# VectorE's subtractions, casts, one-hots and a few additions within SBUF issued as scalar_tensor_tensor

**Trace summary.** The page is one execution under the profiler, slowest core; times in us unless marked ns, Lnnn a source line. Parts: engine busy times, 40 slices in busy tenths (PEclk is TensorE's granted clock), DMA queues, the critical chain, the costliest instruction groups (busy, mean ns, idle before and its releaser), DMA issues.

```text
span 362.2 us, 6820 instructions
## 1 busy us (share of the span) xinstructions
PE 343.3 (95%) x2429; PEld 306.5 (85%) x2429; DVE 232.1 (64%) x436; ACT 193.9 (54%) x456; POOL 196.1 (54%) x172
## 2 busy tenths in 40 slices
PE   8999999999999899989878999989999999799996
PEld 8889898679888699978767699969999898799884
DVE  3999987734485612488898881355448757879700
ACT  4999548637993222273066991258156752457300
POOL 4899266125897330116136997069056970659910
PEclk9999999989999999999999999999999999899999
DMA  7970240029967250000039966145223660312000
GB/s 241 339 243 1 49 134 2 0 66 294 381 204 171 51 118 0 2 0 2 0 107 307 345 194 197 48 148 162 71 67 116 200 213 20 111 49 76 1 29 29
DMA packets 24403, 43.33 MB, mean 120 GB/s; under 512 B 3634, under 2 KB 3634, under 8 KB 24370
## 3 DMA queue, kind: packets, MB, share of 16 engines
q1 hardware_dynamic: 24082, 42.85, 37.9%
q10 hardware_dynamic: 288, 0.05, 0.1%
HBM read 42.37 MB, written 0.52 MB: 118 GB/s over the span
## 4 chain that ended last, share of the span: by engine, by line
PE 83%; DVE 9%; ACT 2%; issue 2%; DMA 1%; POOL 1%; SPq 1%; POOLq 0%; DVEq 0%
PE bank L542 15%; PE bank L529 10%; PE bank L549 7%; PE bank L533 5%; PE bank L824 4%; PE bank L836 4%; PE bank L514 4%; PE bank L838 3%; PE bank L803 3%; PE bank L692 3%; PE bank L520 2%; PE bank L519 2%; PE bank L518 2%; PE bank L715 2%; PE bank L609 2%
## 5 line engine op out<-in xcount | busy, mean ns | idle before, releaser
L1936 POOL TENSOR_TENSOR wl<-wraw,wh 128x512 fp32r<-128x512 f32 x123 | 166.0, 1350 | 71.1 <-ACT wh L1644 62.4
L1644 ACT CAST wh<-wraw 128x512 fp32r<-128x512 f32 (+1 forms) x136 | 78.3, 626 | 16.0 <-PE bank L533 5.2
L542 PE MATMUL bank<-XT,wh 128*128 128x256 f32 x208 | 52.2, 289 | 1.2 <-POOL wl L1936 1.2
L542 PE MATMUL bank<-XT,wl 128*128 128x256 f32 x208 | 51.3, 284 | 0.0
L542 PEld LDWEIGHTS bank<-XT,wh 128*128 128x128 f32 x208 | 40.2, 193 | 1.7 <-issue 1.0
L542 PEld LDWEIGHTS bank<-XT,wl 128*128 128x128 f32 x208 | 40.2, 193 | 0.0
L1926 POOL TENSOR_TENSOR rstd<-ve,half 128x1 f32<-128x1 f32 x14 | 8.5, 608 | 52.8 <-DVE ve L1101 52.7
L1720 ACT ACTIVATE PR<-bank,nmax 128x256 f32<-128x256 f32 (+1 forms) x64 | 29.4, 475 | 3.1 <-DVE nmax L1260 2.8
L1267 DVE COPY PT<-bank 128x512 f32<-128x512 f32 (+1 forms) x32 | 20.2, 650 | 16.3 <-PE bank L824 16.3
L549 PE MATMUL bank<-XT,wh 128*128 128x256 f32 x208 | 28.8, 283 | 0.0
L549 PEld LDWEIGHTS bank<-XT,wh 128*128 128x128 f32 x208 | 26.6, 191 | 0.0
(11 more groups left out here) (295 smaller groups left out, 784.3 us busy)
## 6 DMA issues: line engine op xcount, KB each, us to landing
wraw<-in_weights SPq DMA_DIRECT2D x88, 256.0 KB, 3.6
wraw<-in_sp_w SPq DMA_DIRECT2D x22, 256.0 KB, 4.5
wraw<-in_ffn_w SPq DMA_DIRECT2D x20, 256.0 KB, 5.8
wraw<-in_tm_w SPq DMA_DIRECT2D x16, 256.0 KB, 6.5
rslot<-in_rows SPq DMA_DIRECT2D x9, 256.0 KB, 6.7
X<-in_x SPq DMA_DIRECT2D x2, 256.0 KB, 3.2
router_w<-in_routers SPq DMA_DIRECT2D x1, 512.0 KB
out<-ZN SPq DMA_DIRECT2D x2, 256.0 KB, 2.0
```

Source lines behind the costliest of these rows:

```text
L542: mm(ps[:, f * N:(f + 1) * N], part[:, token(2 * (j % 2) + f)], src[0][:, c, :], start=begin, stop=False, skip_group_check=True)
L1644: s.copy(parts(k)[0], raw(k, choice)).then_inc(high_done, 1)
L1936: g.tensor_tensor(lo, raw(k, choice), hi.bitcast(F32), ALU.subtract).then_inc(low_done[0], 1)
```

**Starting point.**

| | before |
|---|---|
| median of 3 runs | 365.28 us (364.56 to 366.42) |
| the profiled execution | 363.99 us, span 362.2 us |
| TensorE busy (PE) | 343.3 us, 95% |
| VectorE busy (DVE) | 232.1 us, 64%, 436 instructions |
| ScalarE busy (ACT) | 193.9 us, 54% |
| GpSimd busy (POOL) | 196.1 us, 54% |
| chain that ended last | PE 83%, DVE 9%, ACT 2%, issue 2%, DMA 1%, POOL 1% |

**Task.**

```
xn = layernorm(x)
x = x + gnn0(xn, edges, W, b) + linear_attention(xn, Wq, Wk, Wv, Wp)   # elu(.) + 1 feature map
x = x + attention(layernorm(x), expert chosen by a router)
xn = layernorm(x)
x = x + gnn1(xn, edges, edge_weight) + performer(xn, Wq, Wk, Wv, Wo, omega)
h = layernorm(x)                                                       # and now the last stage
s = spatial_expert(h_s); t = temporal_expert(h_t)                      # chosen by a router
x = x + cross_attention(s, t)
x = x + (gelu(ln(x) @ w1.T + b1) @ w2.T + b2)                          # 512 -> 2048 -> 512
```

**Change tried.** Instructions of VectorE whose tensors all lie in SBUF are written as `scalar_tensor_tensor`, which computes (in0 op0 scalar) op1 in1. A subtraction becomes (whole x 1.0) - high; a rounding copy becomes max(g x 1.0, g); the min with 0 becomes min(min(x, 0), x); a weighted one-hot takes its weight as a broadcast tensor in place of a second pointer scalar. The values and the order of the instructions are the same. Copies, casts and one-operand forms thereby get a second tensor that is read from SBUF. Instructions that read a bank are left as they are.

```diff
+            def minus(dst, whole, high):
+                return v.scalar_tensor_tensor(dst, whole, 1.0, high.bitcast(F32), ALU.mult, ALU.subtract)
...
@@ weighted_hots
-                        last = v.tensor_scalar(h[:, c, 2 + i, :], iota16[:, :], edge_f[:, 1, e:e + 1],
-                                               ewr[:, i, e:e + 1].bitcast(F32), ALU.is_equal, ALU.mult)
+                        last = v.scalar_tensor_tensor(h[:, c, 2 + i, :], iota16[:, :], edge_f[:, 1, e:e + 1],
+                                                      ewr[:, i, e:e + 1].bitcast(F32).broadcast_to([P, N]),
+                                                      ALU.is_equal, ALU.mult)
@@ weight_low
-                        v.tensor_tensor(lo, raw(k), hi.bitcast(F32), ALU.subtract).then_inc(low_done[1], 1)
+                        minus(lo, raw(k), hi).then_inc(low_done[1], 1)
@@ elu_in
-                v.tensor_scalar(PT[:, u, :], PR[:, u, :], 0.0, None, ALU.min).then_inc(phi_in, 1)
+                v.scalar_tensor_tensor(PT[:, u, :], PR[:, u, :], 0.0, PR[:, u, :], ALU.min, ALU.min).then_inc(phi_in, 1)
@@ query_low
-                v.tensor_tensor(chunks(QR[1], j), chunks(Q, j), chunks(QR[0], j).bitcast(F32), ALU.subtract)\
-                    .then_inc(q_low, 1)
+                minus(chunks(QR[1], j), chunks(Q, j), chunks(QR[0], j)).then_inc(q_low, 1)
@@ low_of
-                return v.tensor_tensor(chunks(pair[1], j), whole, chunks(pair[0], j).bitcast(F32), ALU.subtract)
+                return minus(chunks(pair[1], j), whole, chunks(pair[0], j))
@@ the body: bias rows and residuals
-                last = v.tensor_tensor(XN[:, t, :], XN[:, t, :], row_there("cr_o"), ALU.add)
+                last = v.scalar_tensor_tensor(XN[:, t, :], XN[:, t, :], 1.0, row_there("cr_o"), ALU.mult, ALU.add)
...
-                link(v.tensor_tensor(X[:, :, :], X[:, :, :], other, ALU.add))
+                link(v.scalar_tensor_tensor(X[:, :, :], X[:, :, :], 1.0, other, ALU.mult, ALU.add))
@@ the body: the MLP
-                link(v.tensor_copy(chunks(G[0], j), gf[j % 4]))
-                v.tensor_tensor(chunks(G[1], j), gf[j % 4], chunks(G[0], j).bitcast(F32), ALU.subtract)\
-                    .then_inc(split_low, 1)
+                link(v.scalar_tensor_tensor(chunks(G[0], j), gf[j % 4], 1.0, gf[j % 4], ALU.mult, ALU.max))
+                minus(chunks(G[1], j), gf[j % 4], chunks(G[0], j)).then_inc(split_low, 1)
```

**Outcome.** The changed kernel takes 372.32 us (median of 4 runs, 369.93 to 373.39) against 365.19 us before. The prediction was 365.7 us and its range ended at 368.2 us.

The account below looks back on a forecast made before the run. TensorE was taken to bound the kernel where the change acts, with VectorE beside it in a little slack. Only the one-hots' 0.4 us was added to 365.3 us, giving 365.7 us, range 363.9 to 368.2.

Parts of the forecast that it names:

- The four minima lose 1.0 us, which the slack mostly takes up: Elu minima on VectorE: about 0.26 us lost each, 1.0 us in all, mostly taken up by VectorE's slack beside TensorE.
- The 0.59 us of waiting at 30.1 us: While the weighted one-hots are built: VectorE still waited 0.59 us for TensorE, taken as a little slack.
- The new form does not get around GpSimd; the subtractions cost what they cost now: VectorE's subtractions: unchanged cost alone and beside GpSimd; an existing scalar_tensor_tensor took 1.60 us behind GpSimd, 0.68 us alone.
- The one-hots may be held by GpSimd's one-hots too; 2 us, of which 0.4 us reaches TensorE: The 28 weighted one-hots, 20 to 48 us: perhaps 2 us on VectorE, about 0.4 us of it reaching TensorE.
- In the MLP +0.15 us per contended cast, 0.9 us for GpSimd against 1.4 us of slack: MLP: six contended casts add 0.9 us for VectorE, at most that for GpSimd; 1.4 us slack, nothing reaches the end.
- The other side that was named: GpSimd held up less, subtractions around 195 to 200 us and weights' low parts some 3 us earlier: 362.5 us; faster 0.10.
- The risk named beside it: The one-hots put VectorE behind: 368 us; chance of slower by over 0.5%: 0.24.

**Why the prediction was wrong: slack was read at one point and spent at another.**

**The main cause.** The elu minima, and to a lesser part the weighted one-hots, made VectorE late in the first 50 us, where it was already busy 17.00 of 18.00 us. Its last group of weighted one-hots then ran beside GpSimd's subtractions, and TensorE waited for it. The four minima lost the faster form (0.43 to 0.69 us each where GpSimd is not in the way, 1.06 us in all). In the new form alone they made the kernel slower by a ratio of 1.0085 (1.0052 to 1.0118). The whole change but for them gave 1.0048 (1.0009 to 1.0086), against 1.018 (1.0144 to 1.0217) with them. With both the minima and the weighted one-hots put back, all other new forms left 1.0015 (0.9979 to 1.0051). The one-hots count for less: with them alone put back the ratio was still 1.0156 (1.011 to 1.0203), which is not told apart from that of the whole change. The ratios of the parts, minima 0.85%, one-hots 0.32% and the rest 0.15%, make 1.3%, and together they cost 1.8%. With intervals of 0.25 to 0.4 points on each side of these numbers, that difference is not resolved.

**How 1 us became 7.** In the trace of the changed kernel VectorE starts the last group of weighted one-hots at 46.02 us, before at 43.32 us. On the way its two low parts of the weight mix_q, which had passed in 1.30 us, met GpSimd's subtractions and took 3.31 us. At the last group GpSimd had begun its own four low parts 0.4 us earlier, at 45.65 us, so the two engines took turns and the group took 7.31 us in place of 3.79. TensorE, with nothing else in its order, waited 4.5 us. Behind that the granted clock was 0.50 from 54 to 58 us. The stage ended 7.3 us late: 4.5 us of wait, and 2.8 us more, most of it at the lower clock. Two one-hots of 0.4 us each added to the kernel before, in the old form, brought the same wait without any new form: the group took 6.71 us, TensorE waited 2.3 us, and the ratio was 1.0068 (1.0035 to 1.0102). So lateness is enough for the wait.

How much of the measured 1.8% is this stall is not shown. With GpSimd's four low parts held back until the group was done, the group took 3.25 us, TensorE's wait for it was gone and the stage ended 5.5 us earlier in the trace. Yet the ratio was 1.0153 (1.0136 to 1.017), and its interval overlaps that of the whole change.

**"The four minima lose 1.0 us, which the slack mostly takes up."** The size was right, the slack was not. The 0.59 us of waiting at 30.1 us was read as slack for the stage. What counted was the margin at the last group: it ended at 47.1 us and TensorE took it up at 48.5 us, 1.4 us. With the minima alone in the new form the group started 0.9 us later and ended 3.9 us later, since it then ran beside GpSimd, and TensorE waited 2.5 us for it. This is the step that failed.

**"The new form does not get around GpSimd; the subtractions cost what they cost now."** Right of the form, but the sum had nothing for subtractions that come late and meet GpSimd for the first time, as the two of mix_q did (3.31 us in place of 1.30). In the MLP a subtraction beside GpSimd takes 1.67 us in either form, alone 0.69 us. The Trainium skill, in "SBUF — State Buffer", section "Who interferes with whom", says that a VectorE instruction with two SBUF inputs contends with a GpSimd instruction that reads SBUF, and that the one that starts first decides who is blocked. By that rule, the trace agrees: 1.60 us for an instruction of 0.68 us.

**"The one-hots may be held by GpSimd's one-hots too; 2 us, of which 0.4 us reaches TensorE."** Right in kind, with a term left out. With the new form in the one-hots alone, four of the eight in the second group, each begun within 0.1 us after one of GpSimd's one-hots, took 0.70 us where the free ones took 0.47 us, about 0.9 us in all; one more met the end of a GpSimd subtraction and took 1.41 us. In the kernel before the same ones took 0.40 to 0.53 us beside GpSimd's, and the one that met the subtraction 1.28 us. What was left out was their own length, 0.47 to 0.48 us in place of some 0.40, by estimate 2 us over all 28. With this form in the one-hots alone the kernel's ratio was 1.0032 (1.0007 to 1.0057), which is 1.2 us (2.0 us between the medians). VectorE was 1.4 us late at the last group, less than the 2 us forecast, and the effect was about three times the 0.4 us.

**"In the MLP +0.15 us per contended cast, 0.9 us for GpSimd against 1.4 us of slack."** Mis-sized. A rounding copy beside GpSimd took 1.78 us in place of 1.52, +0.26 us. GpSimd's sixteen low parts took 26.5 us in place of 24.65, +1.9 us, more than the slack. TensorE waited 0.4 us, and the MLP grew by 0.8 us: 53.48 against 52.67 us in two traces with a like stretch of lower clock, and 52.65 us in the changed kernel against 51.81 us in the kernel before with 0.8 us of work added to VectorE, both at full clock. The stretches have to be alike for this: in the kernel before with the one-hots alone changed, whose MLP is the old one, the MLP took 53.31 us with such a stretch later in it (0.62 from 314 to 318.5 us). The part of the 0.8 us beyond TensorE's wait of 0.4 us was not followed up. It doesn't show in the difference of the two traced executions, since the kernel before had the lower clock there and the changed one had not.

**The lower clock was left out altogether.** Two kernels with nearly the same wait show what it adds. With the minima alone in the new form TensorE waited 2.5 us for the last group, the mean granted clock from 50 to 54 us was 0.62, and the stage ended 4.1 us late. With 0.8 us of work added to VectorE instead it waited 2.3 us, the clock stayed at 1.00, and the stage ended 2.3 us late. TensorE took the group up at 51.1 us in the one and at 50.8 us in the other. So the lower clock cost some 1.5 us there, by an estimate from these numbers (1.8 us between the ends less 0.3 us between the starts), and such a wait does not always bring it.

The other 2.2 us of the traced difference lie between 76 and 184 us. There the granted clock was 0.50 from 174.7 to 176.7 us in the changed kernel, and 1.00 in the same work before, about 1 us; and a weight of the first attention (from in_ffn_w) came later from HBM, with 6.4 us of its transfer on the chain that ended last, another 1.1 us. The kernel before had a stretch at 0.50 too, from about 75 to 78 us, but it cost nothing that can be seen: the changed kernel, at 1.00 in the same work, was 7.3 us behind both ahead of it and after it.

In the trace of the changed kernel with GpSimd held back, 1.8 us of the 4.0 us over the kernel before lie in the first stage, about 1.4 us in a stretch with the clock at 0.50, and 0.8 us in the MLP. What the longer, untraced executions add is left open.

**The other side that was named**, that the new form holds GpSimd up less and so makes the kernel faster, did not occur. With the new form in the one-hots alone GpSimd's four one-hots beside VectorE's took 4.02 us in place of 4.44, but one of its subtractions was held for 3.26 us in place of 1.29, and in the MLP its low parts took longer. The risk named beside it, one-hots that put VectorE behind at 368 us, was the right place at too low a price, and with the smaller of the two sources named.

**What to carry to other kernels.**

Where an engine is busy nearly all of a stage, ask at which instruction another engine will take up its result, and measure the margin there; a wait seen earlier in the stage is not that margin. A tensor_scalar or copy in fp32 within SBUF that gets a second tensor goes from 0.43 to 0.69 us for 128x512, even if nothing else changes. A short delay can slide a group of VectorE instructions behind the start of GpSimd's work on SBUF and multiply its length, so look at what the delayed group will run beside, at who starts first, and at the form of its instructions.

**What the runs showed of the hardware that was not expected.**

VectorE and GpSimd don't share fairly, and both the order of starts and the form decide. Eight scalar_tensor_tensor one-hots in a row that began 1.1 us ahead of GpSimd's subtraction passed at 479 ns each and held it from 45.8 us until they were done, 3.26 us for one subtraction. The same eight, begun 0.4 us behind it, had a median of 976 ns and a longest of 1518 ns. For the old form, tensor_scalar, the same order did not do: eight one-hots that began 1.0 us ahead of GpSimd's subtraction, in the kernel before with the elu minima alone changed, took 0.41 us each until GpSimd began and 1.39 to 1.42 us each from then on, and GpSimd's four subtractions took 1.26 to 1.53 us each. The Trainium skill, in "SBUF — State Buffer", section "SBUF: two separate sides", describes an exclusive lock that the first keeps for a whole instruction. The trace agrees for one instruction; here a run of eight in the new form kept GpSimd out as a whole, and a run in the old form did not.

The old one-hots, tensor_scalar with one tensor and two per-partition scalars, took 401 ns alone and were still held up to 1521 ns beside GpSimd's subtractions. Rounding copies in the new form took 1.78 us beside GpSimd where the subtractions of the same size took 1.67 us. These runs don't tell why.

The Trainium skill, in "VectorE: DVE Perf Modes", section "The perf-mode tier table (the rule you actually need)", gives copies and tensor_scalar in fp32 within SBUF twice the rate of tensor_tensor. The trace agrees that the copy is the faster: 0.42 us for 512 columns, against 0.69 us for its replacement, which is what a tensor_tensor of that size takes too. That is a ratio of 1.6 for the whole instructions, and no run here tells what part of each does not depend on the columns.
